# Three shared-expert blocks move behind the routed tiles, two dispatches into the shared expert, and padding rows are written ahead

## The chip, the cores and the metric

The kernel runs on one core of one Trainium2 chip. The metric is the device time of one execution in microseconds (us); a profiled execution gives a trace of the same program, with a span from the first to the last instruction. Engines: TensorE (PE; PEld is its weight load), VectorE (DVE), ScalarE (ACT), GpSimd (POOL) and SyncE (SP). SP, ACT and POOL also issue DMAs.

## The reference, cut to what matters

One transformer block in f32 on x of 2 x 2048 tokens of width 256: `x + attn(layernorm(x))`, then `x + moe(layernorm(x))`. The attention is linear, in chunks, with 16 heads. The mixture of experts is this:

```python
scores = sigmoid(xf @ w_router)                     # 4096 tokens, 32 experts
# 4 of 8 groups by the sum of their two best, then 6 experts by score + corr_bias
combine[t, e] = scores[t, e] for the 6 picked e, else 0
eo = (silu(xf @ gate_w[e]) * (xf @ up_w[e])) @ down_w[e]        # hidden width 176
routed = sum_e combine[:, e] * eo[e]
shared = (silu(xf @ sh_gate_w) * (xf @ sh_up_w)) @ sh_down_w    # hidden width 352
out = x + routed + shared
```

## The kernel before

The program is three blocks of engine code with a barrier of all engines between them.

*Stage A* (`phase_a`) goes over eight spans of 256 tokens of both batch rows: layernorm, attention, output, second layernorm, router scores. The order of each engine's work is written out by hand in `one_span`. A span's results go to DRAM: `x + attn` to `acc_d[1]`, the normalized rows transposed to `x2nT_d`. One span later DVE routes the tokens (`routing`: `add_bias`, `group_scores`, `pick_groups`, `pick_experts`, `find_rows`): for each token and each of its six experts it finds a row of `rows_d`, where expert e has a region of `REGION` = 4224 rows; `next_row` counts on. POOL then runs `dispatch` (L243): 24 indirect DMAs, each of which scatters 128 rows of 257 floats (256 values and the token's number) from `xp[p]` into `rows_d`, and at its end a wait that raises `dispatched`. The last step of `find_rows` writes `slots`, the rows that the scatter reads, so it waits for `dispatched` of the dispatch before (L218). In stage A POOL runs the dispatches of spans 0 to 6 and waits for all of them (L492). SP loads the experts' gate and up weights a piece per span, the next x, and stores the results.

*Stage B* (`phase_b`) is the shared expert on eight blocks of 512 tokens, named (i, s) from (0, 0) to (3, 1), and beside it the routing of the last span. For a block TensorE does three `gate_up` steps (8 matmuls each) and one `down` (24 matmuls); ACT takes the sigmoid of each step, DVE's `hidden` two products of it, and `take_output` copies the result, which SP stores in `acc_d[0]`. The block's columns come by `load` from `x2nT_d` into one of two buffers `xs`. ACT issues the load of all down weights `wd` (two DMAs of 2.8 MB) after its first two sigmoids. POOL runs the dispatch of span 7 and then 33 indirect DMAs that write 128 padding rows each behind the rows of every expert and at the end of `rows_d`; a padding row holds zeros and the number of a row past the tokens. DVE's `make_table` builds the list of 224 tiles (start row and expert), TensorE turns it, and `read_table` puts it where the sequencers read it. When scatters and padding have landed, SP loads the first four tiles.

*Stage C* (`phase_c`) goes over the 224 tiles of 128 rows, in rounds of eight: SP loads a tile's rows (`xe`), TensorE turns them, multiplies by the expert's gate and up weights, turns the hidden values and multiplies by `wd`; ACT and DVE stand between these; POOL adds the result to `acc_d[0]` or `acc_d[1]` in turn with an accumulating scatter (L1433), each after the add two before has landed. After the last add SP loads both sums of each block (`s0`, `s1`), DVE adds them, ACT stores the block to `out`: eight blocks, four buffers.

Semaphores order all of it; FREE marks a buffer's first use.

Of the kernel before, what the change touches and what calls it, by code (L numbers as in the profile page):

```python
# [9 lines left out]
I32 = mybir.dt.int32  # L10
# [33 lines left out]
SUMS = 4  # L44
FREE = 1
# [14 lines left out]
def moe_block_kernel(nc, x, wq, wk, wv, wo, fq1_w, fq1_b, fq2_w, fq2_b, fk1_w, fk1_b, fk2_w, fk2_b,  # L60
# [9 lines left out]
    with ExitStack() as ctx:  # L70
# [57 lines left out]
        xp = [[None] * B, [sb(f"xp1_{b}", [P, ST, ROW]) for b in range(B)]]  # L128
# [8 lines left out]
        zeroed = sem("zeroed")  # L137
        have = locals()
# [119 lines left out]
def phase_a(nc, ctx, sb, sem, sems, g):  # L258
# [9 lines left out]
    with ExitStack() as own:  # L268
# [58 lines left out]
        xp[0][:] = t2("xp0_", [P, ST, ROW])  # L327
# [51 lines left out]
        def _(sp):  # L379
# [58 lines left out]
            sp.wait_ge(zeroed, 32)  # L438
# [5 lines left out]
        def _(pool):  # L444
# [32 lines left out]
            link(pool.iota(first_i[:], pattern=[[REGION, E]], base=1, channel_multiplier=0))  # L477
# [586 lines left out]
def phase_b(nc, ctx, sb, sem, sems, g):  # L1064
# [4 lines left out]
    with ExitStack() as own:  # L1069
# [4 lines left out]
        pad_row = t1("pad_row", [P, ROW])  # L1074
        pad_slots = t1("pad_slots", [P, E + 1], U32)
        pad_f = t1("pad_f", [P, E + 1])
        jj_i = t1("jj_i", [P, 2], I32)
        jj = t1("jj", [P, 2])
        cnt = t1("cnt", [P, E])
# [11 lines left out]
        xe = [t1(f"xe{s}", [P, ROW]) for s in range(SLOTS)]  # L1091
# [7 lines left out]
        xs = [g["xs0"], t3("xs1", [P, KD, SP_TOK])]  # L1099
# [11 lines left out]
        pad_made = sem("pad_made")  # L1111
        padded = sem("padded")
# [9 lines left out]
        NSH = T // SP_TOK  # L1122
        STEPS = NSH // 2
# [8 lines left out]
        def _(sp):  # L1132
            def load(i, s):
                at = (2 * i + s) * SP_TOK
                sp.dma_start(xs[s][:], x2nT_d[:, :, bass.ds(at, SP_TOK)]).then_inc(xs_loaded[s], 16)

            def store(i, s):
                sp.wait_ge(ys_made[s], FREE + 2 * i + 2)
                sp.dma_start(acc_d[0][bass.ds((2 * i + s) * SP_TOK, SP_TOK), :].rearrange("(t p) d -> p t d", p=P),
                             ys[:]).then_inc(sh_stored[s], 16)  # L1140
# [11 lines left out]
            sp.wait_ge(padded, 16 * (E + 1))  # L1152
            for s in range(SLOTS):
                row = sp.value_load(table_i[0:1, 0, s:s + 1], min_val=0, max_val=NROWS - P)
                sp.dma_start(xe[s][:], rows_d[bass.ds(row, P), :]).then_inc(row_loaded[s], 16)
            store(STEPS - 1, 1)

        @block.scalar
        def _(act):
            act.wait_ge(g["sh_loaded"], 64)  # L1160

            def one_body(i, first):
                for s in range(2):
                    for n, (f0, fn) in enumerate(FT):
                        u = (3 * s + n) // 2
                        q = (3 * s + n) % 2
                        act.wait_ge(gate_ready[q], 3 * i + u + 1)
                        nc.scalar.activation(sig[q][0:fn, :], pb[0:fn, 2 * q, :], ACT.Sigmoid).then_inc(sig_made[q], 1)  # L1168
                        if first and s == 0 and n < 2:

                            act.wait_ge(xs_loaded[n], 16)
                            act.dma_start(wd[0:MH, :, n, :], g["down_w"][:, n * MH:(n + 1) * MH, :].rearrange(
                                "e p d -> p e d")).then_inc(down_loaded, 16)

            one_body(0, True)
            with act.Fori(1, STEPS) as i:
                one_body(i, False)
            act.wait_ge(down_loaded, 32)

        @block.gpsimd  # L1180
        def _(pool):
# [10 lines left out]
            link(pool.memset(pad_row[:], 0.0))  # L1192
            link(pool.iota(pad_row[:, D:ROW].bitcast(I32), pattern=[[0, 1]], base=T, channel_multiplier=1))
            link(pool.iota(jj_i[:], pattern=[[P, 2]], base=0, channel_multiplier=1))
            link(pool.memset(onesE[:], 1.0))
            dispatch(pool, R, NSPAN - 1, 1)
# [10 lines left out]
        def _(dve):  # L1207
# [8 lines left out]
            def make_table():  # L1216

                link(nc.vector.tensor_scalar(pad_f[:, 0:E], next_row[:], part_f[:, 0:1], -1.0, ALU.add, ALU.add))
                link(nc.vector.tensor_scalar(pad_f[:, E:E + 1], part_f[:], float(E * REGION), None, ALU.add))
                nc.vector.tensor_copy(pad_slots[:], pad_f[:]).then_inc(pad_made, 1)  # L1220

                dve.wait_ge(pool_step, 4)
                link(nc.vector.tensor_tensor(cnt[:], next_row[:], first_row[:], ALU.subtract))
                link(nc.vector.tensor_scalar(cnt_i[:], cnt[:], float(P - 1), None, ALU.add))
# [3 lines left out]
                link(nc.vector.tensor_copy(jj[:], jj_i[:]))  # L1228

                link(nc.vector.tensor_tensor(before[:], bc(tile_end[:], 1, 2), bc(jj[:], 2, E), ALU.is_le))  # L1230
                link(nc.vector.tensor_reduce(expert[:], before[:], AX_X, ALU.add))
                link(nc.vector.tensor_tensor(started[:], before[:], bc(tiles_of[:], 1, 2), ALU.mult))
                link(nc.vector.tensor_reduce(tile_at[:], started[:], AX_X, ALU.add))
                link(nc.vector.tensor_tensor(tile_at[:], jj[:], tile_at[:], ALU.subtract))
                link(nc.vector.tensor_scalar(inside[:], expert[:], float(E) - 0.5, float(P), ALU.is_lt, ALU.mult))
# [50 lines left out]
            hidden(0, 1, 2)  # L1286
            read_table()
            with dve.Fori(1, STEPS) as i:
                for s in range(2):
                    hidden(i, s, 0)  # L1290
                    take_output(*before_it(i, s))
                    for n in range(1, 3):
                        hidden(i, s, n)
            take_output(STEPS - 1, 1)

        @block.tensor
        def _(pe):
# [40 lines left out]
            with pe.Fori(1, STEPS) as i:  # L1338
                for s in range(2):
                    pe.wait_ge(xs_loaded[s], 16 * i + 16)  # L1340
                    gate_up(i, s, 0)
                    down(*before_it(i, s))
                    gate_up(i, s, 1)
                    gate_up(i, s, 2)
            down(STEPS - 1, 1)

        shared.close()  # L1347
        phase_c(nc, sb, sem, sems, g, wd, table_i, xe, row_loaded, pb, sh_stored, FREE + 16 * STEPS)


def phase_c(nc, sb, sem, sems, g, wd, table_i, xe, row_loaded, pb, sh_stored, all_stored):

    rows_d, acc_d, ident, wgu = (g[k] for k in ("rows_d", "acc_d", "ident", "wgu"))
    passed = g["passed"]
    out = g["out"].rearrange("b l d -> (b l) d")
    with ExitStack() as own:
        def ring(name, n, shape):
# [9 lines left out]

        room = wgu[:].rearrange("p e k c -> p (e k c)")[:, 0:2 * SUMS * 4 * D].rearrange(
            "p (n s t d) -> p n s t d", n=2, s=SUMS, t=4)
        s0, s1 = ([room[:, n, s, :, :] for s in range(SUMS)] for n in range(2))  # L1370

# [4 lines left out]
        sums_loaded, so_made, so_stored = (sems(n, SUMS) for n in ("sums_loaded", "so_made", "so_stored"))  # L1376
# [16 lines left out]
        with nc.Block() as block:  # L1393

            @block.sync
            def _(sp):
                def one_round(r, first):
                    for s in range(SLOTS if first else 0, UNROLL):
# [4 lines left out]
                        sp.dma_start(xe[z][:], rows_d[bass.ds(row, P), :]).then_inc(row_loaded[z], 16)  # L1403
# [6 lines left out]
                with sp.Fori(0, T // SP_TOK // SUMS) as i:  # L1410
                    for s in range(SUMS):

                        sp.wait_ge(so_stored[s], FREE + 16 * i)
                        for n, dst in enumerate((s0, s1)):
                            sp.dma_start(dst[s], acc_d[n][bass.ds((SUMS * i + s) * SP_TOK, SP_TOK), :].rearrange(  # L1415
                                "(t p) d -> p t d", p=P)).then_inc(sums_loaded[s], 16)
# [192 lines left out]
```

## Time and profile before

| | |
|---|---|
| time, median of 3 runs | 1216.92 us (1215.26 to 1225.17) |
| profiled execution: time, span | 1216.55 us, 1214.8 us |
| mean granted TensorE clock | 0.954 of full |
| busy: PE, PEld, DVE, ACT, POOL | 1066.7, 779.0, 574.3, 375.9, 574.9 us |
| DMA | 146.39 MB, 121 GB/s in the mean |
| tile adds on POOL (L1433) | 224, 1560 ns each |
| dispatch scatters on POOL (L250) | 192, 971 ns each |

Busy time is that of an engine's instructions; a wait is not busy. The time of an execution is a little longer than its span. A row of a timeline has the start, the duration, engine and line, what is written from what is read, the count and, in brackets, the idle time ahead of it with what ended it.

### The profile page before, as it was taken

The page shows a single profiled execution, that of the slowest core. Times are in us where ns is not written, and L with a number is a line of the kernel's source. Part 1 is how long each engine was busy: PE and PEld are TensorE (multiplying, and loading weights), DVE is VectorE, ACT ScalarE, POOL GpSimd, SP SyncE. Part 2 cuts the span into 40 slices and gives each one's busy share as a digit, 9 for nine tenths or more (in the row PEclk, how much of TensorE's full clock was granted, in tenths as well). Part 3 has the DMA queues.
Part 4 walks back from the last instruction along what each step waited for, and adds up shares of the span by engine and source line. Part 5 has one row for each costly group of instructions (what it writes and reads, how often), then busy time and mean ns, then how long its engine had stood idle before and what let it go on. Part 6 is the DMA issues. An engine that isn't in the chain of part 4 may idle for free.

```text
span 1214.8 us, 23940 instructions
## 1 busy us (share of the span) xinstructions
PE 1066.7 (88%) x6256; PEld 779.0 (64%) x6257; DVE 574.3 (47%) x1750; ACT 375.9 (31%) x1015; POOL 574.9 (47%) x481
## 2 busy tenths in 40 slices
PE   4999999999997086999899999999999999999940
PEld 3777777777774043455677777777777777777730
DVE  3546666757656043333344444444444444444422
ACT  1344544543552000110233333333333333333310
POOL 2000744744745516720266566556556665656540
PEclk9999999999998587999999999999999999999975
DMA  4112643643634267532366666666666666666659
GB/s 131 51 58 79 194 127 124 204 128 122 190 125 141 97 142 210 171 104 69 66 104 103 98 103 103 102 97 104 104 97 103 103 103 100 100 102 103 100 118 342
DMA packets 137381, 146.39 MB, mean 121 GB/s; under 512 B 13830, under 2 KB 128102, under 8 KB 137350
## 3 DMA queue, kind: packets, MB, share of 16 engines
q0 software_dynamic: 43056, 59.00, 27.6%
q1 hardware_dynamic: 83488, 75.95, 22.3%
q10 hardware_dynamic: 10806, 11.04, 3.4%
q8 instruction: 18, 0.29, 0.1%
q14 instruction: 13, 0.11, 0.0%
HBM read 69.93 MB, written 76.01 MB: 120 GB/s over the span
## 4 chain that ended last, share of the span: by engine, by line
PE 44%; DMA 5%; issue 2%; SPq 0%; DVE 0%; ACT 0%; POOL 0%; POOLq 0%; ACTq 0%; DVEq 0%
PE pb L1538 21%; PE pb L1548 16%; PE pb L1526 4%; PE pb L1558 4%; DMA acc_d<-ye,token 3%; DMA wgu<-acc_d 2%; DMA out<-wgu 1%; SPq L1415 0%; DVE wgu L1516 0%; POOL acc_d L1433 0%; ACT xeT L1447 0%; DVE ye L1487 0%; ACT sg L1460 0%; POOLq L157 0%; POOLq L156 0%
## 5 line engine op out<-in xcount | busy, mean ns | idle before, releaser
L1433 POOL DMA_INDIRECT acc_d<-ye,token x224 | 349.3, 1560 | 299.7 <-DVE ye L1487 124.9
L250 POOL DMA_INDIRECT rows_d<-xp,slots x192 | 186.4, 971 | 274.7 <-issue 168.9
L1538 PE MATMUL pb<-wgu,xeT 128*128 x896 | 304.8, 461 | 2.2 <-ACT xeT L1447 2.2
L1548 PE MATMUL pb<-wd,hT 88*128 x896 | 234.9, 384 | 10.5 <-issue 10.4
L1538 PEld LDWEIGHTS pb<-wgu,xeT 128*128 128x128 f32 x896 | 170.6, 191 | 63.4 <-issue 3.6
L1460 ACT ACTIVATE sg<-pb 128x177 f32<-128x177 f32 x224 | 71.7, 320 | 385.7 <-PE pb L1538 385.7
L1548 PEld LDWEIGHTS pb<-wd,hT 88*128 88x128 f32 x896 | 152.1, 190 | 31.8 <-issue 18.3
L1498 DVE COPY token<-xe 128x1 uint32<-128x1 uint32 x224 | 34.4, 154 | 263.5 <-ACT sg L1460 253.4
L881 PE MATMUL pg<-xnT,wqk 128*128 128x256 f32 x512 | 119.8, 386 | 0.2 <-ACT xnT L520 0.2
L1487 DVE COPY ye<-pb 128x256 f32<-128x256 f32 x224 | 95.1, 425 | 41.4 <-PE pb L1548 23.9
L881 PEld LDWEIGHTS pg<-xnT,wqk 128*128 128x128 f32 x512 | 96.1, 192 | 17.9 <-issue 5.2
L1526 PEld LDWEIGHTS pb<-ident,xe 128*128 128x128 f32 x448 | 62.6, 140 | 62.2 <-issue 38.1
L1502 DVE SCALAR_TENSOR_TENSOR h<-hg,sg,pb 128x176 f32<-128x176 f32 x224 | 89.1, 398 | 8.0
L721 DVE TENSOR_TENSOR sT<-pg,cmask 128x1024 f32<-128x1024 f32 x64 | 75.4, 1219 | 30.5 <-PE pg L916 27.8
L1447 ACT ACTIVATE xeT<-pb 128x256 f32<-128x256 f32 x224 | 86.1, 384 | 9.9 <-PE pb L1526 9.8
L1526 PE MATMUL pb<-ident,xe 128*128 128x128 f32 x448 | 85.5, 273 | 2.4 <-PEq L1347 2.4
L1558 PE MATMUL pb<-ident,h 128*88 128x128 f32 x448 | 85.5, 273 | 0.2 <-DVE h L1502 0.2
L1453 ACT ACTIVATE hT<-pb 88x256 f32<-88x256 f32 x224 | 83.0, 370 | 1.1 <-PE pb L1558 1.1
L1305 PE MATMUL pb<-xs,shg 128*128 128x512 f32 (+1 forms) x96 | 49.3, 638 | 38.5 <-POOLq L1183 27.0
L1499 DVE TENSOR_TENSOR hg<-pb,sg 128x176 f32<-128x176 f32 x224 | 74.0, 330 | 0.0
L1252 DVE TENSOR_TENSOR sig<-pb,sig 128x512 f32<-128x512 f32 (+1 forms) x24 | 16.5, 689 | 103.1 <-ACT sig L1168 102.9
L1168 ACT ACTIVATE sig<-pb 128x512 f32<-128x512 f32 (+1 forms) x24 | 14.2, 595 | 161.9 <-PE pb L1305 153.8
(191 smaller groups left out, 1118.7 us busy)
## 6 DMA issues: line engine op xcount, KB each, us to landing
xe<-rows_d SPq DMA_DIRECT2D x224, 128.5 KB, 2.4
wgu<-acc_d SPq DMA_DIRECT2D x16, 512.0 KB, 7.0
wgu<-in_L_ffn_gate_w SPq DMA_DIRECT2D x16, 352.0 KB
wgu<-in_L_ffn_up_w SPq DMA_DIRECT2D x16, 352.0 KB
wd<-in_L_ffn_down_w ACTq DMA_DIRECT2D x2, 2816.0 KB
xt<-in_L_attn_x SPq DMA_DIRECT2D x16, 256.0 KB, 2.9
xr<-in_L_attn_x SPq DMA_DIRECT2D x16, 256.0 KB, 4.3
acc_d<-x SPq DMA_DIRECT2D x16, 256.0 KB, 2.9
```

Of the source, the lines that this page charges most:

```text
L250: pool.indirect_dma_start(R["rows_d"][:, :], bass.IndirectOffsetOnAxis(ap=R["slots"][:, b * ST + t, k:k + 1], axis=0), R["xp"][p][b][:, t, ...
L721: nc.vector.tensor_tensor(sT[u % 2][:, f, :, :, :], pg[:, :, f * SPAN:(f + 1) * SPAN].rearrange("p r (a m) -> p r a m", m=P), bc(bc(cmask[ ...
L881: ins = nc.tensor.matmul(pg[:, bank(b, o), m * SPAN:(m + 1) * SPAN], wqk[:, 2 * (r // 2) + m, k, (r % 2) * P:(r % 2 + 1) * P], xnT[b][:, k ...
L1433: pool.indirect_dma_start(acc_d[s % 2][:, :], bass.IndirectOffsetOnAxis(ap=token[s][:], axis=0), ye[z][:], None, compute_op=ALU.add).then_ ...
L1447: nc.scalar.activation(xeT[p][:].rearrange("p k t -> p (k t)"), pb[:, p, 0:2 * P], ACT.Copy)\
L1453: nc.scalar.activation(hT[p][:].rearrange("p k t -> p (k t)"), pb[0:MH, 4 + p, 0:2 * P], ACT.Copy)\
L1487: nc.vector.tensor_copy(ye[z][:], pb[:, 6 + s % 2, 0:D]).then_inc(ye_made[s % 2], 1)
L1502: nc.vector.scalar_tensor_tensor(out=h[p][:], in0=hg[p][:], scalar=sg[p][:, M:M + 1], in1=pb[:, 2 + p, M + 1:WIDE], op0=ALU.mult, op1=ALU. ...
L1526: ins = nc.tensor.transpose(pb[:, p, k * P:(k + 1) * P], xe[z][:, k * P:(k + 1) * P], ident[:])
L1538: ins = nc.tensor.matmul(pb[:, 2 + p, 0:WIDE], xeT[p][:, k, :], wgu[:, bass.ds(e, 1), k, :].rearrange("p o c -> p (o c)"), start=(k == 0), ...
L1548: ins = nc.tensor.matmul(pb[:, 6 + p, 0:D], hT[p][:, k, :], wd[0:MH, bass.ds(e, 1), k, :].rearrange("p o d -> p (o d)"), start=(k == 0), s ...
L1558: ins = nc.tensor.transpose(pb[0:MH, 4 + p, k * P:(k + 1) * P], h[p][:, k * MH:(k + 1) * MH], ident[:])
```

## The change

Stage A runs only the dispatches of spans 0 to 5; those of spans 6 and 7 are issued by POOL in stage B. Both `xp` buffers therefore live on, and the four tile buffers `xe` lie in `xp[0]`. Each expert's rows begin 128 rows into its region; SP fills these 128 rows of four experts per span in stage A with the padding row, and POOL's 33 padding scatters are gone. The tiles of an expert are laid from its last row down, so that the last tile reaches into the padding below. Of the shared blocks five (`EARLY`) stay in stage B, written out without a loop, with the loads issued as soon as a buffer's last gate-up is done; DVE runs the routing of the last span earlier. Blocks (2,1), (3,0), (3,1) follow the tiles in stage C. Their rows of `acc_d[0]` are filled with zeros in stage A, and DVE adds their result to the two loaded sums. SP now also issues the stores to `out`; each of the eight blocks has sum buffers of its own.

```diff
@@ phase_a
+            def pad_regions(i):
+                few = E // NSPAN
+                sp.dma_start(g["rows_d"][bass.ds(i * (few * REGION), few * REGION), :].rearrange(
+                    "(e r) d -> r e d", r=REGION)[0:P], bc(pad_row[:], 1, few)).then_inc(g["padded"], 16)
             def one_span(i, input_left, last):
                 load_experts(i)
+                pad_regions(i)
                 if input_left:
                     next_input(i + 2)
...
+            late_rows = acc_d[0][(NBLK - LATE) * SP_TOK:T, :].rearrange("(t p) d -> p t d", p=P)
+            sp.dma_start(late_rows, bc(zeros[:], 1, LATE * SP_TOK // P)).then_inc(zeroed, 16)
+            sp.dma_start(g["rows_d"][E * REGION:NROWS, :], pad_row[:]).then_inc(g["padded"], 16)
             residual(0)
...
-            sp.wait_ge(zeroed, 32)
+            sp.wait_ge(zeroed, 48)
+            sp.wait_ge(g["padded"], 16 * (NSPAN + 1))
...
-            link(pool.iota(first_i[:], pattern=[[REGION, E]], base=1, channel_multiplier=0))
+            link(pool.iota(first_i[:], pattern=[[REGION, E]], base=P + 1, channel_multiplier=0))
+            link(pool.memset(pad_row[:], 0.0))
+            link(pool.iota(pad_row[:, D:ROW].bitcast(I32), pattern=[[0, 1]], base=T, channel_multiplier=1))
...
-            with pool.Fori(1, NSPAN - 1, 2) as i:
+            with pool.Fori(1, NSPAN - 3, 2) as i:
                 dispatch(pool, R, i, 1)
                 dispatch(pool, R, i + 1, 0)
+            dispatch(pool, R, NSPAN - 3, 1)
             for b in range(B):
-                pool.wait_ge(R["scattered"][b], 16 * ST * TOPK * (NSPAN - 1))
+                pool.wait_ge(R["scattered"][b], 16 * ST * TOPK * (NSPAN - 2))
@@ phase_b
-        xe = [t1(f"xe{s}", [P, ROW]) for s in range(SLOTS)]
+        xe = [g["route"]["xp"][0][s // ST][:, s % ST, :] for s in range(SLOTS)]
...
+            def load_after(i, s):
+                sp.wait_ge(gate_ready[s], 3 * (i - 1) + s + 2)
+                load(i, s)
...
             load(0, 1)
-            with sp.Fori(0, STEPS - 1) as i:
-                for s in range(2):
-                    store(i, s)
-                    load(i + 1, s)
-            store(STEPS - 1, 0)
+            load_after(1, 0)
+            store(0, 0)
+            load_after(1, 1)
+            store(0, 1)
+            load_after(2, 0)
+            store(1, 0)
             sp.wait_ge(table_ready, 1)
             for b in range(B):
                 sp.wait_ge(R["scattered"][b], 16 * ST * TOPK * NSPAN)
-            sp.wait_ge(padded, 16 * (E + 1))
...
-            store(STEPS - 1, 1)
+            load_after(2, 1)
+            store(1, 1)
+            load_after(3, 0)
+            store(2, 0)
...
+            dispatch(pool, R, NSPAN - 2, 0)
             dispatch(pool, R, NSPAN - 1, 1)
-            pool.wait_ge(pad_made, 1)
-            for e in range(E + 1):
-                pool.indirect_dma_start(rows_d[:, :], bass.IndirectOffsetOnAxis(ap=pad_slots[:, e:e + 1], axis=0),
-                                        pad_row[:], None).then_inc(padded, 16)
-            pool.wait_ge(padded, 16 * (E + 1))
...
-            hidden(0, 0, 0)
             add_bias()
             group_scores()
+            pick_groups()
+            hidden(0, 0, 0)
+            pick_experts()
             hidden(0, 0, 1)
-            pick_groups()
+            find_rows()
             hidden(0, 0, 2)
-            pick_experts()
             hidden(0, 1, 0)
-            find_rows()
+            make_table()
             take_output(0, 0)
             hidden(0, 1, 1)
-            make_table()
+            read_table()
             hidden(0, 1, 2)
-            read_table()
...
             for n in range(3):
                 gate_up(0, 0, n)
+            rank(nc, pe, R, pb[:, 6, :], NSPAN - 1)
             pe.wait_ge(xs_loaded[1], 16)
             gate_up(0, 1, 0)
-            rank(nc, pe, R, pb[:, 6, :], NSPAN - 1)
             down(0, 0)
             gate_up(0, 1, 1)
-            gate_up(0, 1, 2)
             pe.wait_ge(table_made, 1)
...
+            gate_up(0, 1, 2)
@@ phase_c, SP after the last add
+                for k in range(2):
+                    load_sums(k)
+                i, s = blocks[-1]
+                sp.wait_ge(gate_ready[s], 3 * (i - 1) + s + 2)
+                sp.dma_start(xs[s][:], x2nT_d[:, :, (2 * i + s) * SP_TOK:(2 * i + s + 1) * SP_TOK])\
+                  .then_inc(xs_loaded[s], 16)
+                for k in range(2, SUMS):
+                    load_sums(k)
+                for k in range(SUMS, NBLK):
+                    store_sum(k - SUMS)
+                    load_sums(k)
+                for k in range(NBLK - SUMS, NBLK):
+                    store_sum(k)
@@ phase_c, DVE after the last tile
+                for n in range(3):
+                    hidden(0, n)
+                hidden(1, 0)
+                whole_sum(0)
+                whole_sum(1)
+                hidden(1, 1)
+                whole_sum(2)
+                hidden(1, 2)
+                whole_sum(3)
+                hidden(2, 0)
+                whole_sum(4)
+                late_sum(0)
+                hidden(2, 1)
+                hidden(2, 2)
+                late_sum(1)
+                late_sum(2)
@@ phase_c, TensorE: in the last round, ahead of the last two tiles' down steps, and after it
+                        if s == UNROLL:
+                            late_gate_up(0, 0)
...
+                late_gate_up(0, 1)
+                late_gate_up(0, 2)
+                for m in range(1, len(blocks)):
+                    late_gate_up(m, 0)
+                    late_down(m - 1)
+                    late_gate_up(m, 1)
+                    late_gate_up(m, 2)
+                late_down(len(blocks) - 1)
```

`late_gate_up`, `late_down` and the late `hidden` are those of stage B on other PSUM banks. `whole_sum(k)` waits for both loads of block k and adds them in one step; `late_sum(m)` does the same and then adds the late result in two halves as TensorE makes them, and `store_sum` stores late blocks in two halves.

## Rows read from the trace of the kernel before

**Rows 1.** Stages: window, length, PE, PEld, DVE, ACT, POOL busy, clock, DMA, GB/s.
```profile
397.00:424.00 27.00, 0.15 (x1) 0.18 (x2) 0.00 (x0) 0.90 (x2) 14.68 (x16) 0.50 0.24 84
...
450.00:474.00 24.00, 12.73 (x37) 6.82 (x37) 8.18 (x26) 1.19 (x2) 18.21 (x20) 0.78 0.87 235
474.00:570.00 96.00, 92.84 (x281) 52.51 (x280) 29.81 (x44) 9.54 (x16) 36.65 (x38) 0.97 0.37 120
...
583.00:1167.00 584.00, 570.68 (x2688) 427.86 (x2688) 272.00 (x895) 195.09 (x672) 345.62 (x222) 1.00 0.62 100
...
1180.00:1215.00 35.00, 0.00 (x0) 0.00 (x0) 9.80 (x8) 0.00 (x0) 0.00 (x0) 0.50 1.00 341
```

**Rows 2.** Waits of SP's queue, 380 to 580 us: in total, times, longest.
```profile
SPq L268 <- PEq L268: 24.0, 1, 24.0
```

**Rows 3.** POOL in order of time, end of stage A and stage B.
```profile
386.00 0.97 POOL L250 DMA_INDIRECT rows_d<-xp,slots  x1 [10.17 <-DVE slots L219]
...
415.28 0.96 POOL L250 DMA_INDIRECT rows_d<-xp,slots  x1 [0.30 <-issue]
424.20 0.31 POOL L1192 MEMSET pad_row<- 128x257 f32 x1 [7.96 <-POOLq L268]
...
482.95 0.96 POOL L1200 DMA_INDIRECT rows_d<-pad_row,pad_slots  x1 [3.05 <-DMA rows_d<-xp,slots]
```

**Rows 4.** TensorE in order of time, from the end of stage A to stage C.
```profile
396.38 0.47 PE L1002 MATMUL pr<-ident,lgT 128*128 128x128 f32 x1 [0.39 <-ACT lgT L571]
423.85 3.75 PE L1305 MATMUL pb<-xs,shg 128*128 128x512 f32 x4 [27.00 <-POOLq L1183]
...
446.12 8.16 PE L1319 MATMUL pb<-shd,hs 128*128 128x256 f32 x24
...
473.01 3.78 PE L1305 MATMUL pb<-xs,shg 128*128 128x512 f32 x4 [8.33 <-DMA xs<-x2nT_d]
...
529.85 5.36 PE L1319 MATMUL pb<-shd,hs 128*128 128x256 f32 x24
535.04 1.88 PE L1305 MATMUL pb<-xs,shg 128*128 128x512 f32 x4
...
545.35 5.36 PE L1319 MATMUL pb<-shd,hs 128*128 128x256 f32 x24
...
575.58 5.43 PE L1319 MATMUL pb<-shd,hs 128*128 128x256 f32 x24 [2.17 <-issue]
583.37 0.41 PE L1526 MATMUL pb<-ident,xe 128*128 128x128 f32 x2 [2.35 <-PEq L1347]
```

**Rows 5.** POOL in order of time, start of the kernel.
```profile
5.69 0.31 POOL L473 MEMSET zeros<- 128x256 f32 x1
```

**Rows 6.** DMA, 449.5 to 474 us: a queue's packets, MB, share; an issue, landing.
```profile
q0 software_dynamic: 771, 2.12, 28.0%
...
xs<-x2nT_d SPq DMA_DIRECT2D x1, 512.0 KB, 16.4
```

**Rows 7.** DMA of the whole span: issues, KB each, median us to landing.
```profile
acc_d<-x SPq DMA_DIRECT2D x16, 256.0 KB, 2.9
...
xs<-x2nT_d SPq DMA_DIRECT2D x8, 512.0 KB, 5.3
```

**Rows 8.** DVE in order of time, stage B: a product of `hidden`.
```profile
446.30 0.69 DVE L1261 TENSOR_TENSOR hs<-pb,sig 128x512 f32<-128x512 f32 x1
```

**Rows 9.** TensorE in order of time, the last tiles.
```profile
1163.74 1.03 PE L1548 MATMUL pb<-wd,hT 88*128 x4
...
1165.22 1.94 PE L1548 MATMUL pb<-wd,hT 88*128 x8
```

**Rows 10.** SP in order of time, the tail.
```profile
1176.44 26.95 SPq L1415 DMA_DIRECT2D wgu<-acc_d  x16
```

**Rows 11.** POOL in order of time, adds of the last tiles.
```profile
1128.24 1.56 POOL L1433 DMA_INDIRECT acc_d<-ye,token  x1 [1.61 <-DVE ye L1487]
...
1163.98 1.56 POOL L1433 DMA_INDIRECT acc_d<-ye,token  x1 [1.16 <-DMA acc_d<-ye,token]
```

More of the change, by code:

```diff
@@ L44 @@
 SUMS = 4
+NBLK = T // SP_TOK
+LATE = 3
 FREE = 1
@@ L127, in moe_block_kernel @@
         cbias = sb("cbias", [P, E])
-        xp = [[None] * B, [sb(f"xp1_{b}", [P, ST, ROW]) for b in range(B)]]
+        xp = [[sb(f"xp{p}_{b}", [P, ST, ROW]) for b in range(B)] for p in range(2)]
         score_made = sem("score_made")
@@ L137, in moe_block_kernel @@
         zeroed = sem("zeroed")
+        padded = sem("padded")
         have = locals()
@@ L1121, in phase_b @@
         FT = [(0, P), (P, P), (2 * P, MS - 2 * P)]
-        NSH = T // SP_TOK
-        STEPS = NSH // 2
+        EARLY = [(n // 2, n % 2) for n in range(NBLK - LATE)]
         R = g["route"]
@@ L1160, in _ @@
             act.wait_ge(g["sh_loaded"], 64)
[L1162 to L1177, printed above, removed]
+            for i, s in EARLY:
+                for n, (f0, fn) in enumerate(FT):
+                    u = (3 * s + n) // 2
+                    q = (3 * s + n) % 2
+                    act.wait_ge(gate_ready[q], 3 * i + u + 1)
+                    nc.scalar.activation(sig[q][0:fn, :], pb[0:fn, 2 * q, :], ACT.Sigmoid).then_inc(sig_made[q], 1)
+                    if (i, s) == (0, 0) and n < 2:
+                        act.wait_ge(xs_loaded[n], 16)
+                        act.dma_start(wd[0:MH, :, n, :], g["down_w"][:, n * MH:(n + 1) * MH, :].rearrange(
+                            "e p d -> p e d")).then_inc(down_loaded, 16)
             act.wait_ge(down_loaded, 32)
@@ L1273, in _ @@
                 nc, dve, R, pb[:, 6, :], NSPAN - 1)
-            hidden(0, 0, 0)
             add_bias()
             group_scores()
+            pick_groups()
+            hidden(0, 0, 0)
+            pick_experts()
             hidden(0, 0, 1)
-            pick_groups()
+            find_rows()
             hidden(0, 0, 2)
-            pick_experts()
             hidden(0, 1, 0)
-            find_rows()
+            make_table()
             take_output(0, 0)
             hidden(0, 1, 1)
-            make_table()
+            read_table()
             hidden(0, 1, 2)
-            read_table()
[L1288 to L1294, printed above, removed]
+            for i, s in EARLY[2:]:
+                hidden(i, s, 0)
+                take_output(*before_it(i, s))
+                for n in range(1, 3):
+                    hidden(i, s, n)
+            take_output(*EARLY[-1])
         @block.tensor
@@ L1366, in phase_c, with piece @@
         token = [sb(f"token{s}", [P, 1], U32, own) for s in range(UNROLL)]
-        room = wgu[:].rearrange("p e k c -> p (e k c)")[:, 0:2 * SUMS * 4 * D].rearrange(
-            "p (n s t d) -> p n s t d", n=2, s=SUMS, t=4)
-        s0, s1 = ([room[:, n, s, :, :] for s in range(SUMS)] for n in range(2))
+        room = wgu[:].rearrange("p e k c -> p (e k c)")
+        taken_room = 0
+        def piece(n):
+            nonlocal taken_room
+            taken_room += n
+            return room[:, taken_room - n:taken_room]
+        s0, s1 = ([piece(4 * D).rearrange("p (t d) -> p t d", t=4) for _ in range(NBLK)] for _ in range(2))
+        sig = [piece(SP_TOK) for _ in range(2)]
+        hs = [[piece(SP_TOK) for _ in FT] for _ in blocks]
         added = sems("added", SLOTS)
@@ L1409, in _, with rows_of @@
                     sp.wait_ge(added[z], 16 * (NT // SLOTS))
[L1410 to L1416, printed above, removed]
+                def rows_of(dram, k, t0=0, t1=4):
+                    return dram[k * SP_TOK + t0 * P:k * SP_TOK + t1 * P, :].rearrange("(t p) d -> p t d", p=P)
@@ new lines, in load_sums, with store_sum @@
+                def load_sums(k):
+                    for n, dst in enumerate((s0, s1)):
+                        sp.dma_start(dst[k], rows_of(acc_d[n], k)).then_inc(sums_loaded[k % SUMS], 16)
+                def store_sum(k):
+                    if k < NBLK - LATE:
+                        sp.wait_ge(so_made, k + 1)
+                        sp.dma_start(rows_of(out, k), s0[k]).then_inc(so_stored, 16)
+                    else:
+                        for half in range(2):
+                            sp.wait_ge(so_made, NBLK - LATE + 2 * (k - (NBLK - LATE)) + half + 1)
+                            sp.dma_start(rows_of(out, k, 2 * half, 2 * half + 2), s0[k][:, 2 * half:2 * half + 2, :])\
+                              .then_inc(so_stored, 16)
@@ L1471, in _ @@
                 hidden_turned(ROUNDS - 1, UNROLL - 1)
-                with act.Fori(0, T // SP_TOK // SUMS) as i:
-                    for s in range(SUMS):
-                        act.wait_ge(so_made[s], i + 1)
-                        act.dma_start(out[bass.ds((SUMS * i + s) * SP_TOK, SP_TOK), :].rearrange(
-                            "(t p) d -> p t d", p=P), s0[s]).then_inc(so_stored[s], 16)
-                for s in range(SUMS):
-                    act.wait_ge(so_stored[s], FREE + 16 * (T // SP_TOK // SUMS))
+                for i, s in blocks:
+                    for n, (f0, fn) in enumerate(FT):
+                        q = (3 * s + n) % 2
+                        act.wait_ge(gate_ready[q], 3 * i + (3 * s + n) // 2 + 1)
+                        nc.scalar.activation(sig[q][0:fn, :], pb[0:fn, 2 * (1 - q), :], ACT.Sigmoid)\
+                          .then_inc(sig_made[q], 1)
             @block.vector
@@ L1512, in _, with hidden, add_accs, whole_sum @@
                     taken(ROUNDS - 1, s)
-                with dve.Fori(0, T // SP_TOK // SUMS) as i:
-                    for s in range(SUMS):
-                        dve.wait_ge(sums_loaded[s], 32 * i + 32)
-                        nc.vector.tensor_tensor(s0[s], s0[s], s1[s], ALU.add).then_inc(so_made[s], 1)
+                def hidden(m, n):
+                    i, s = blocks[m]
+                    f0, fn = FT[n]
+                    q = (3 * s + n) % 2
+                    turn = 3 * i + (3 * s + n) // 2 + 1
+                    dve.wait_ge(sig_made[q], turn)
+                    nc.vector.tensor_tensor(sig[q][0:fn, :], pb[0:fn, 2 * (1 - q), :], sig[q][0:fn, :], ALU.mult)\
+                      .then_inc(sgu_made[q], 1)
+                    dve.wait_ge(sgu_made[q], turn)
+                    nc.vector.tensor_tensor(hs[m][n][0:fn, :], pb[0:fn, 2 * (1 - q) + 1, :], sig[q][0:fn, :], ALU.mult)\
+                      .then_inc(hs_made[q], 1)
+                def add_accs(k):
+                    dve.wait_ge(sums_loaded[k % SUMS], 32 * (k // SUMS) + 32)
+                    return nc.vector.tensor_tensor(s0[k], s0[k], s1[k], ALU.add)
+                def whole_sum(k):
+                    add_accs(k).then_inc(so_made, 1)
+                def late_sum(m):
+                    i, s = blocks[m]
+                    k = 2 * i + s
+                    add_accs(k).then_inc(accs_added, 1)
+                    dve.wait_ge(accs_added, m + 1)
+                    for half in range(2):
+                        dve.wait_ge(late_y, 2 * m + half + 1)
+                        part = s0[k][:, 2 * half:2 * half + 2, :]
+                        nc.vector.tensor_tensor(part, pb[:, 4 + 2 * (m % 2) + half, :].rearrange("p (t d) -> p t d", t=2),
+                                                part, ALU.add).then_inc(so_made, 1)
+                for n in range(3):
[14 more added lines that the diff above has]
+                late_sum(2)
             @block.tensor
```

116 lines of the change are left out of this document (78 added, 38 removed).

## The prediction, made before the change was run

> **What bounds the kernel now.** I read the table of stages first, then the waits of SP's queue, then the order of time on each engine. The stages [rows 1]: attention to 397 us; a hole in which TensorE does 0.15 us of 27; the shared expert to 583; the 224 tiles to 1167, TensorE busy 571 of 584 us; and a tail to 1215 in which it does nothing while the DMA engines are full (1.00) at 341 GB/s. So the tiles are TensorE's own time, and hole and tail belong to others. SP's waits name the hole: SP stood 24.0 us at the barrier that ends stage A [rows 2]. POOL shows why [rows 3]: the scatter of span 6 was issued from 386.00 to 416.25 and POOL came free at 424.2, while TensorE's last work of the stage starts at 396.38 and the shared expert at 423.85 [rows 4]. In stage B TensorE is the bound (92.8 of 96 us from 474 on [rows 1]). POOL's 33 padding scatters start at 482.95 [rows 3] and, at 1.27 us each, end at 525, some 45 us before the first four tiles are loaded, behind a store that waits for a shared block. Removing them is worth nothing in itself today; it makes the path short enough for the rest.
>
> **The change, part by part.** All on the clock of the old trace.
>
> *Start of the kernel.* Two more links ahead of `consts_made`: a memset of 128x257 (0.31 us for 128x256 [rows 5]) and an iota of one column, less than that, with their waits 0.6 us, on everybody's path. Lost: **0.6**.
>
> *Stage A.* SP issues one zero fill of 1.57 MB at the start and 0.53 MB of padding per span; in its queue they stand ahead of the x loads, which are issued a span ahead of their use. Per span of 40 us that is 13 GB/s beside the 121 GB/s that the page has as its mean, and POOL had 10.17 us to spare between two dispatches [rows 3]. I take 0; bounds 0 to 5 us. With span 6's scatter gone POOL is free early, and SP, who arrives at 423.5 - 24.0 = 399.5 [rows 2], is the last. TensorE starts 0.4 later, at **399.9** for 423.85. SP's new wait on `padded` adds nothing: the last piece is issued at the start of the last span.
>
> *Stage B until the dispatch is through.* Here the hole comes back in part. DVE now runs the routing first and reaches `find_rows`, whose last step waits for `dispatched` of span 6, because it overwrites `slots`. Behind it on DVE stand `hidden(0,0,2)`, `hidden(0,1,0)` and the table; for `hidden(0,0,2)` waits TensorE's `down(0,0)`. TensorE itself gets four gate-up steps and the rank done, to about 415, and then waits. (From one down's start to the next is a block, 545.35 - 529.85 = 15.5 us; the down is 5.2 of it, and each of the three gate-up steps 3.44 [rows 4].) POOL's first scatter comes 1.4 us after TensorE's start, 401.3 (memset and iota, then its queue [rows 3]); 24 instructions 1.273 apart end at 431.6. For the landing there are two ends. After the old last dispatch POOL went on 3.05 us after it [rows 3]: 434.6. But then the `wd` load was nearly over; now `wd` (5.77 MB, issued behind the first two sigmoids) runs beside the whole scatter. In 449.5 to 474, where both ran, 20 instructions of 131.6 KB were issued, 2.63 MB, and 2.12 MB moved [rows 6], 87 GB/s; 3.16 MB at that are 36.3 us, 437.6, and I take **438.0**, nearest to this row. The far end is 446: the xs load in that window landed after 16.4 us [rows 6], 11 over its usual 5.3 [rows 7].
>
> The Trainium skill, DMA: Bandwidth & Descriptors, section Queues, rings and completion order, says that each DMA engine takes turns between its queues, packet by packet. Read as fair shares, that would leave the scatter, which asks for 103 GB/s, unhindered; the row has it 0.51 MB behind. By the rule the sum would be 3.4 us shorter.
>
> Then `slots`, and two DVE steps of 0.69 us [rows 8]: TensorE goes on at **440.0**, after a stall of 25 us. The old stage's longest, 8.33 us for xs [rows 4], goes: that load is issued right after the last gate-up that reads its buffer, near 411, and has until 456.
>
> *Stage B after it.* The first down is 8.0 us long, as it was after the smaller stall ahead of 446.12 (8.16, the end of it beside the next step [rows 4]): 448.0. Two gate-up steps and four transposes of the table (DVE has it by 446): 455.5. Three blocks of 15.5: 502.0. The last down waits 2.17 for its hidden part and runs 5.43 [rows 4]: 509.6. Tiles begin 2.36 later, as before: **512.0** for 583.37. The second dispatch hides: POOL issues it from 439 to 469, and SP wants its rows only after `store(1,0)`, near 482. Were that cover gone, each us there would count.
>
> So stages A and B give back 583.4 - 512.0 = **71.4 us**: 24.0 of hole, and 47.4 in stage B, where three blocks (46.5) go and the stalls stay about as long as they were.
>
> *The tiles.* The same instructions, 224 times; only the row numbers differ. 0, bounds -3 to +5 for loops laid out anew.
>
> *The tail.* TensorE ends the down of tile 221 at 1164.6 [rows 9]. Then one late gate-up 3.4, the two last tiles 2.0: 1170.0. Eight gate-ups and two downs, 8 x 3.44 + 2 x 5.2 = 37.9: 1207.9. Last down: 2.2 waiting, 5.2 running: 1215.3; the last half-add 0.7, as for a 128x512 step from PSUM [rows 8], and a store of 256 KB at 2.9 [rows 7]: 1219.1, where the old tail ended at 1214.8. Lost: **4.3**. The transfers nearly tie with it. They started at 1176.44 [rows 10]; a late gate-up ahead of the last two downs moves that to some 1177.4. Up to the last sum come eight pairs of loads of 1.05 MB, four stores and the moved xs load, 11.0 MB; at 341 GB/s [rows 1] that is 32.3 us and some 2 to land, 1211.7, when DVE wants it at 1212.8. Bounds of the tail: -2 (the last down's wait gone) to +13 beyond the 4.3 (rival 2).
>
> *Sum.* -71.4 + 0.6 + 4.3 = -66.5. The profiled execution took 1216.55 us (span 1214.8, 1.75 around it), 0.4 below the median of the runs shown: 1216.55 - 66.5 = **1150.1 us**.
>
> **The rivals.**
> 1. *The wd load does not hold the scatter back.* It lands 3.05 us after its last issue: 1147. For: the scatter starts 3 us ahead of wd. Against: rows 6. The fair-share rule of the page named above would give this.
> 2. *The tail goes to the DMA.* DVE runs in order, and a sum that waits for its two loads holds the hidden steps behind it, and so TensorE. At 235 GB/s, what the mixed queues moved in 450 to 474 [rows 1], 11.0 MB take 46.8 us; the last operands land at 1226, then some 2.6 of adds and 2.9 of store: 1231.7, 12.6 more than in the sum: 1163. Against: the old tail's transfers, of the same shapes, ran at 341.
> 3. *The scatter is starved further*, to 446: 1158. For: the xs load's 16.4 us.
> 4. *Stage A does not end earlier.* Some 5 us between the landing of the old scatter and POOL's freedom at 424.2 [rows 3] are not accounted for; if something else holds the barrier, 24 come back: 1174. Against: SP was there at 399.5, and from 397 on DVE does nothing and ACT 0.9 us [rows 1].
> 5. *Slower: the adds become the bound of the tiles.* POOL's add waits for the add two before into the same table. Seven such pairs take 1128.24 to 1163.98 [rows 11], 5.11 us each; TensorE needs 584 / 112 = 5.21 per pair of tiles. Past a cycle of 5.21 the adds decide, and past 5.21 + 66.5 / 112 = 5.80 the kernel is slower than before: 1217 and up. For: they are that near. Against: a tile still adds 128 rows of 1 KB into the same two tables, whichever end it is laid from.
>
> **How the numbers follow.** The forecast with its small terms, 1143 to 1156: 0.68, of which rival 1 is 0.17. Rival 2: 0.11. Rival 3: 0.10. Rival 4: 0.05. Rival 5: 0.03. Better than 1143: 0.03. The range 1142 to 1166 takes in 1 to 3 and leaves out 0.1 or a little more. One per cent, 12 us, is about what a measurement of this kernel can tell from no change; faster by more than that is everything but rival 5 and a stray: 0.96; within it 0.01, slower 0.03.
>
> **What would show it.** TensorE's first shared matmul near 400; POOL issuing 48 scatters in two bunches in stage B with a gap of some 7 us; DVE waiting at `slots` until near 438, with TensorE idle from 415 to 440; no wait for xs; the first tile matmul near 514; 20.7 us per eight tiles as now; in the tail TensorE without waits on sums, and a 256 KB store as the last transfer. I am wrong if TensorE in the tail waits for DVE behind a sum, if the scatter's landing comes outside 434 to 446, or if the spans of stage A grow under SP's extra writes.

## The result and the profile after

The changed kernel takes 1146.84 us (median of 4 runs, 1145.14 to 1149.08) against 1216.64 for the kernel before beside it: a ratio of 0.9418, 95% interval 0.9385 to 0.9451. The prediction was 1150.1 us, its range 1142 to 1166. The profiled execution took 1147.26 us, with a span of 1145.2.

The stages of the kernel after, in the columns of [rows 1]: stretch, length, busy time of PE, PEld, DVE, ACT and POOL with their instructions, granted clock, DMA share, GB/s.

```profile
397.00:414.00 17.00, 16.13 (x46) 6.96 (x46) 8.68 (x47) 1.51 (x4) 11.33 (x15) 0.84 0.60 169
414.00:438.00 24.00, 0.55 (x3) 0.06 (x1) 1.76 (x5) 1.08 (x2) 13.14 (x14) 0.61 0.81 238
438.00:509.70 71.70, 67.28 (x212) 40.51 (x212) 26.91 (x54) 6.55 (x11) 22.43 (x24) 0.96 0.44 130
509.70:1089.00 579.30, 567.59 (x2678) 426.16 (x2679) 270.71 (x892) 194.72 (x671) 343.29 (x221) 1.00 0.63 101
1089.00:1134.00 45.00, 43.58 (x132) 23.70 (x130) 21.56 (x31) 5.62 (x10) 5.94 (x4) 1.00 0.87 268
1134.00:1145.00 11.00, 7.12 (x24) 5.66 (x24) 5.58 (x7) 0.00 (x0) 0.00 (x0) 0.84 0.43 146
```

The hole of 27 us between stages A and B is gone, and a new one of 24 us stands inside stage B, with 0.55 us of matmuls and the DMA engines 0.81 busy. In the old tail TensorE did nothing and the DMA engines were full; now TensorE works 43.6 us of 45 in it.

TensorE in order of time, from the end of stage A to stage C (start, us, line, [idle before <- releaser]); it answers to [rows 4].

```profile
395.79 0.47 PE L1018 MATMUL pr<-ident,lgT 128*128 128x128 f32 x1 [0.39 <-ACT lgT L587]
397.87 3.75 PE L1316 MATMUL pb<-xs,shg 128*128 128x512 f32 x4 [1.60 <-POOLq L1199]
...
412.62 1.88 PE L1316 MATMUL pb<-xs,shu 128*128 128x512 f32 x4
437.95 8.09 PE L1330 MATMUL pb<-shd,hs 128*128 128x256 f32 x24 [23.45 <-DVE hs L1273]
...
456.61 5.36 PE L1330 MATMUL pb<-shd,hs 128*128 128x256 f32 x24
...
501.95 5.46 PE L1330 MATMUL pb<-shd,hs 128*128 128x256 f32 x24 [2.13 <-DVE hs L1273]
509.78 0.41 PE L1619 MATMUL pb<-ident,xp 128*128 128x128 f32 x2 [2.37 <-PEq L1357]
```

TensorE stands from 414.5 to 437.95, until DVE writes `hs`. DVE in the same stretch shows what DVE itself waited for:

```profile
436.12 0.18 DVE L222 TENSOR_SCALAR slots<-stop 128x32 uint32<-128x32 f32 x1 [23.75 <-POOLq L160]
...
437.20 0.69 DVE L1273 TENSOR_TENSOR hs<-pb,sig 96x512 f32<-96x512 f32 x1
```

And POOL shows the scatter behind that wait: 24 issues up to 430.0, then 7.20 us of waiting until `slots` is written, then the second bunch.

```profile
399.69 1.01 POOL L253 DMA_INDIRECT rows_d<-xp,slots  x1 [0.95 <-POOL cnt L1210]
...
429.04 0.97 POOL L253 DMA_INDIRECT rows_d<-xp,slots  x1 [0.30 <-issue]
437.21 0.97 POOL L253 DMA_INDIRECT rows_d<-xp,slots  x1 [7.20 <-DVE slots L222]
```

### The profile page after: what moved, and what is told of

Its sections match the earlier page's. It is cut to its first block, busy times and chain, and to the rows that moved or that the text cites. A ratio compares the mean times of both kernels' runs of the same rounds, so it can differ in the third digit from the quotient of the medians.

```text
span 1145.2 us, 23758 instructions
## 1 busy us (share of the span) xinstructions
PE 1061.7 (93%) x6256; PEld 778.2 (68%) x6257; DVE 574.0 (50%) x1750; ACT 375.8 (33%) x1015; POOL 542.8 (47%) x449
## 4 chain that ended last, share of the span: by engine, by line
PE 54%; issue 1%; ACT 0%; DVE 0%
PE pb L1631 23%; PE pb L1641 18%; PE pb L1619 4%; PE pb L1651 4%; PE pb L1670 3%; PE pb L1685 2%; ACT xeT L1498 0%; DVE wgu L1591 0%; ACT sg L1511 0%
## 5 line engine op out<-in xcount | busy, mean ns | idle before, releaser
L1548 DVE COPY token<-xp 128x1 uint32<-128x1 uint32 x224 | 34.4, 154 | 263.3 <-ACT sg L1511 255.3
L1619 PEld LDWEIGHTS pb<-ident,xp 128*128 128x128 f32 x448 | 62.5, 140 | 62.3 <-issue 38.1
L1619 PE MATMUL pb<-ident,xp 128*128 128x128 f32 x448 | 85.5, 273 | 2.4 <-PEq L1357 2.4
L1330 PE MATMUL pb<-shd,hs 128*128 128x256 f32 (+1 forms) x120 | 29.6, 407 | 25.6 <-DVE hs L1273 25.6
L1651 PEld LDWEIGHTS pb<-ident,h 128*88 128x88 f32 x448 | 51.8, 122 | 0.8 <-issue 0.7
L552 ACT ACTIVATE a<-pg,rep 128x256 f32<-128x256 f32 x64 | 30.1, 470 | 60.0 <-PE pg L897 59.6
```

Of the source, the lines that this page charges most:

```text
L1619: ins = nc.tensor.transpose(pb[:, p, k * P:(k + 1) * P], xe[z][:, k * P:(k + 1) * P], ident[:])
L1651: ins = nc.tensor.transpose(pb[0:MH, 4 + p, k * P:(k + 1) * P], h[p][:, k * MH:(k + 1) * MH], ident[:])
```

## The experiments

Each kernel's ratio is taken against runs of the kernel before on the same chip. The kernels ran on three chips, whose medians of the kernel before are 1215.80, 1215.88 and 1216.02 us, so their times are set beside each other here. Each experiment starts from the changed kernel unless said otherwise.

**Is the hole `slots` alone?** Two buffers for `slots`, so that `find_rows` doesn't wait for span 6's scatter:

```diff
-        slots = sb("slots", [P, NB, 8], U32)
+        slots = [sb(f"slots_{n}", [P, NB, 8], U32) for n in range(2)]
...
-            dve.wait_ge(R["dispatched"][b], FREE + j)
+            dve.wait_ge(R["dispatched"][b], FREE + j - early)
```

> The changed kernel with two slots buffers, so that the last find_rows need not wait for the dispatch of span 6. If the one slots buffer is what keeps TensorE idle in stage B, DVE goes on at 412 instead of 436; the next thing in the way is ACT, which is held until 420.7 by the issue of its second wd load, so TensorE's down(0,0) starts near 423 for 438: 15 us less, about 1132. If POOL's second dispatch or something else bounds the stage, less than 3 us change, 1144 to 1147.

Measured: 1135.12 us (1130.69 to 1139.51), ratio 0.9347 [0.9304, 0.9391], 11.7 us below the change by the medians; its profiled span is 15.0 us shorter than that of the change. `slots` was written at 413.83 after 0.22 us, and TensorE's first down came at 423.24 instead of 437.95. A wait of 7.5 us is left there. TensorE and ACT of this run:

```profile
423.24 7.66 PE L1330 MATMUL pb<-shd,hs 128*128 128x256 f32 x24 [7.50 <-DVE hs L1273]
```
```profile
408.47 0.60 ACT L1188 ACTIVATE sig<-pb 128x512 f32<-128x512 f32 x1 [2.77 <-PE pb L1316]
408.48 12.52 ACTq L1192 DMA_DIRECT2D wd<-in_L_ffn_down_w  x1
421.05 1.08 ACT L1188 ACTIVATE sig<-pb 96x512 f32<-96x512 f32 x2 [11.98 <-issue]
```

The hole had a second floor: ACT needed 12.52 us to issue the second half of `wd`, and its next sigmoid stood behind that. In the change the same issue took 13.40 us and was hidden behind the wait for `slots`.

**Is what is left the issue of wd?** The same, with `wd` in eight pieces of 0.7 MB, one behind each sigmoid:

```diff
-                    if (i, s) == (0, 0) and n < 2:
-
-                        act.wait_ge(xs_loaded[n], 16)
-                        act.dma_start(wd[0:MH, :, n, :], g["down_w"][:, n * MH:(n + 1) * MH, :].rearrange(
-                            "e p d -> p e d")).then_inc(down_loaded, 16)
+                    step = 3 * (2 * i + s) + n - 0
+                    if 0 <= step < 8:
+                        half, e0 = step % 2, 8 * (step // 2)
+                        act.dma_start(wd[0:MH, e0:e0 + 8, half, :],
...
```

> Two slots buffers, and wd loaded in eight pieces of 0.7 MB, one behind each of the first eight sigmoids, so that ACT is not held. By my theory TensorE then has no stall at the start of stage B: five blocks of 15.5 us from 398, two of low clock, end near 481; SP's first tile loads wait for the second scatter until 472 to 476, just in time. Tiles start near 485 for 510: 24 us less, about 1123. If the second scatter's landing is the bound instead, tiles start at 490 or later, 1128 or more.

Measured: 1125.76 us (1123.95 to 1127.54), ratio 0.9258 [0.9229, 0.9287], the fastest kernel of this study. An issue takes 0.30 us (the first 0.56), the first down follows the gate-ups without a stall, and stage C starts 24.0 us earlier than in the change:

```profile
416.66 5.46 PE L1331 MATMUL pb<-shd,hs 128*128 128x256 f32 x24
...
485.83 0.41 PE L1620 MATMUL pb<-ident,xp 128*128 128x128 f32 x2 [2.32 <-PEq L1358]
```

That it ended near 1126 and not lower: its tiles took 582.7 us from the first expert matmul to the start of the down of tile 221, against 576.8 in the change (511.50 to 1088.31). Part of it goes with the clock, 0.79 in the first 22.5 us of the tiles against 0.92; the cause of the rest isn't settled.

**Does wd hold the scatter back (rival 1)?** One buffer for `slots` as in the change, and the eight pieces only from the fifth sigmoid on, so that none is issued ahead of the scatter's landing (`step = 3 * (2 * i + s) + n - 4` in the edit above).

> The changed kernel with its one slots buffer, wd in eight pieces behind the fifth to twelfth sigmoid, that is, after the dispatch of span 6 has landed. If wd beside it is what makes the scatter land 6.1 us after its last issue, it lands about 3 after, and the kernel is 3 us faster, 1144. If the queue of 24 scatters alone does it, no change in the landing, 1147. If the wd load now comes too late for the first tile, slower by up to 10.

Measured: 1144.9 us (1143.36 to 1146.29), ratio 0.9424 [0.9396, 0.9452], not to be told from the change by its time. The trace tells it: stage B began 2.4 us later than in the change (400.24), and stage C 1.9 us earlier (507.85). POOL and DVE of this run:

```profile
402.06 1.01 POOL L253 DMA_INDIRECT rows_d<-xp,slots  x1 [0.95 <-POOL cnt L1211]
...
431.46 0.97 POOL L253 DMA_INDIRECT rows_d<-xp,slots  x1 [0.30 <-issue]
```
```profile
434.09 0.18 DVE L222 TENSOR_SCALAR slots<-stop 128x32 uint32<-128x32 f32 x1 [19.70 <-POOLq L160]
```

From the last issue's end to `slots` it is 434.09 - 432.43 = 1.7 us; with `wd` beside it 436.12 - 430.01 = 6.1. From first issue to `slots`: 32.0 against 36.4; in four other runs with `wd` in two loads beside the scatter, and DVE waiting at `slots` for it, it is 36.2 to 36.5. So the load costs the scatter 4.4 us.

**Does the tail hang on its transfers (rival 2)?** The loads of `acc_d[1]` left out, the first sum added to itself:

```diff
-                    for n, dst in enumerate((s0, s1)):
-                        sp.dma_start(dst[k], rows_of(acc_d[n], k)).then_inc(sums_loaded[k % SUMS], 16)
+                    sp.dma_start(s0[k], rows_of(acc_d[0], k)).then_inc(sums_loaded[k % SUMS], 16)
...
-                    return nc.vector.tensor_tensor(s0[k], s0[k], s1[k], ALU.add)
+                    return nc.vector.tensor_tensor(s0[k], s0[k], s0[k], ALU.add)
```

> The changed kernel, whose tail loads only one of the two sums of each block (the loads of acc_d[1] are left out, and DVE adds the first to itself). 4.2 of 13.1 MB less. If TensorE bounds the tail, at most 1 us is gained: 1146. If the transfers bound it, as they did before the change, up to 12 us: 1135.

Measured: 1147.15 us (1145.21 to 1150.32), ratio 0.9443 [0.9411, 0.9476]: no gain. The same 33 us of the tail in the change and then in this run, in the columns of the stages:

```profile
1101.00:1134.00 33.00, 31.58 (x98) 17.76 (x96) 17.26 (x22) 4.16 (x7) 0.00 (x0) 1.00 1.04 349
```
```profile
1101.00:1134.00 33.00, 32.66 (x100) 18.09 (x98) 16.69 (x21) 3.88 (x7) 0.00 (x0) 1.00 0.77 241
```

In the change the DMA engines are as full as in the old tail, 349 GB/s, and still it is TensorE that sets the end: with nearly a third of the traffic gone the end doesn't move.

**What is the moved dispatch worth without the rest?** The kernel before with span 6's dispatch in stage B, its own padding, its own order of DVE and all eight blocks ahead of the tiles:

```diff
-            with pool.Fori(1, NSPAN - 1, 2) as i:
+            with pool.Fori(1, NSPAN - 3, 2) as i:
...
+            dispatch(pool, R, NSPAN - 3, 1)
...
+            dispatch(pool, R, NSPAN - 2, 0)
```

> The kernel before with one part of the change: the dispatch of span 6 runs in stage B instead of A; padding scatters, all eight blocks in stage B and the order of DVE stay as they were. My theory: stage B starts near 398 for 424, but DVE waits for the dispatch at slots until 436; in the old order two hidden steps more stand ahead of that wait, so TensorE stalls less, and the old 8 us wait for xs lies in the same time. 24 us faster than before, about 1193. If the hole only moves from one side of the barrier to the other, 0 to 5 us faster, 1212 to 1217.

Measured: 1198.18 us (1193.06 to 1199.85), ratio 0.9837 [0.9787, 0.9887]: 17.6 us, not 24. The ratio's interval reaches from 14 to 26 us, so it is the trace that shows the miss, and not the time. I had taken it that the longer stage would hide the load of `xs`. TensorE waited 10.11 us for it, in this kernel:

```profile
442.97 1.01 PE L1337 MATMUL pb<-ident,table 128*1 128x128 f32 x4 [6.44 <-DVE cnt L1242]
454.09 3.77 PE L1306 MATMUL pb<-xs,shg 128*128 128x512 f32 x4 [10.11 <-DMA xs<-x2nT_d]
```

SP issued that load at 438.04, behind the store of the first block's result (437.44). DVE copied this result only at 435.98, after its wait at `slots`. The next run puts the load ahead of that store, as the change does:

```diff
             load(0, 1)
-            with sp.Fori(0, STEPS - 1) as i:
+            sp.wait_ge(gate_ready[0], 2)
+            load(1, 0)
+            store(0, 0)
+            store(0, 1)
+            load(1, 1)
+            with sp.Fori(1, STEPS - 1) as i:
```

> The kernel before with span 6's dispatch in the shared expert, as only_dispatch_moved, and with SP's first xs load of the loop, (1,0), issued as soon as TensorE has read that buffer for the last time, ahead of the store that waits for ys. In only_dispatch_moved SP issued it at 438.04, behind that store, and TensorE waited 10.11 us for it at 454.09. Theory, the order of SP's queue made that wait: the load goes out near 413, the wait is gone, 1198.2 - 10 = about 1188, at most 1190. Rival, beside the wd load and two scatters any xs load comes late and TensorE's next wait grows by as much: 1198 as before, with a wait for DMA or DVE of 8 us or more left between 443 and 460. If the earlier load takes turns with the scatter and pushes its landing (435.4 there) back, part comes back: 1190 to 1195.

Measured: 1187.76 us (1187.48 to 1188.05), ratio 0.9766 [0.9726, 0.9806]. The wait for `xs` is gone:

```profile
442.51 1.01 PE L1342 MATMUL pb<-ident,table 128*1 128x128 f32 x4 [4.56 <-DVE cnt L1247]
443.31 3.02 PE L1311 MATMUL pb<-xs,shg 128*128 128x512 f32 x4
...
447.89 5.36 PE L1325 MATMUL pb<-shd,hs 128*128 128x256 f32 x24
```

By the medians the order of SP's queue is worth 10.4 us in this kernel, and stage B is 10.0 us shorter in the traces (396.68 to 553.30 against 397.24 to 563.84). The change has this order too, which its title doesn't name; what it is worth inside the change was not run by itself.

This trace shows one thing more. It has the old order of DVE, with two hidden steps ahead of the wait at `slots`, and TensorE reaches its second down 51.2 us after the start of stage B (447.89). In the change it takes 58.7 us (456.61) for the same steps, though `slots` comes as late in both. So moving the routing ahead of the hidden steps on DVE seems to cost the change some 7.5 us while that wait stands; no run tests it alone.

**What is the padding ahead of time worth?** The change with 33 padding scatters behind the last dispatch again (they write the padding's values once more), and SP waiting for them ahead of the first tile loads:

```diff
...
+            for e in range(E + 1):
+                pool.indirect_dma_start(rows_d[:, :], bass.IndirectOffsetOnAxis(ap=again_slots[:, e:e + 1], axis=0),
+                                        again_row[:], None).then_inc(again, 16)
+            pool.wait_ge(again, 16 * (E + 1))
...
+            sp.wait_ge(again, 16 * (E + 1))
```

> The changed kernel with 33 padding scatters added again on POOL behind the last dispatch (they write the same padding rows once more), and SP's tile loads waiting for them. I said that removing them was worth nothing before the change but makes the path short enough after it: POOL ends near 515 instead of 467, the first tile rows and behind them SP's last two stores come late, tiles start near 529 for 510: 19 us slower than the changed kernel, about 1166. If padding is hidden here as it was before, 1147.

Measured: 1168.07 us (1166.11 to 1168.77), ratio 0.9605 [0.9561, 0.965]: 21 us slower than the change. POOL and TensorE:

```profile
471.29 1.00 POOL L1221 DMA_INDIRECT rows_d<-again_row,again_slots  x1 [0.28 <-POOL again_slots L1219]
...
512.15 0.97 POOL L1221 DMA_INDIRECT rows_d<-again_row,again_slots  x1 [0.30 <-issue]
```
```profile
529.13 0.66 PE L1630 MATMUL pb<-ident,xp 128*128 128x128 f32 x2 [18.71 <-PEq L1368]
```

In the kernel before these scatters were hidden ([rows 3]: issues from 482.95 on, stage C at 583). With three blocks fewer ahead of the tiles they are the last to be ready. Part of the price is SP's queue behind them: SP issued the first tile loads at 516.53 and the last two stores of stage B after those. DVE's copy of the last block waited 23.56 us, until 526.84, for the store ahead of it, and the last store went out at 528.15, just ahead of the tiles. So the 21 us are what the padding costs with SP's queue in this order.

## Why the prediction was right, and which of its terms missed

It forecast the end of the span at 1214.8 - 66.5 = 1148.3, and the trace has 1145.2. The error of -3.1 us is made of four parts: the start of stage B -2.6, stage B -0.2, the tiles -1.8, the tail +1.5. (The prediction's own terms for the end of the tail, 1215.3 + 0.7 + 2.9, give 1218.9 and not 1219.1; its sum is 0.2 us too long by that.)

*Start of stage B:* TensorE began at 397.87, where 399.9 + 0.6 was forecast. The 0.6 for the constants is there (POOL's last memset at 10.41 instead of 9.83). SP's zero fills and padding cost stage A nothing. That it ended 1.2 us earlier than forecast comes from two steps at its head, before and then after:

```profile
18.62 5.23 PE L845 MATMUL pg<-sq,sT 128*128 128x128 f32 x32 [2.87 <-DVE kT L688]
28.28 8.86 PE L881 MATMUL pg<-xnT,wqk 128*128 128x256 f32 x32 [0.25 <-ACT xnT L520]
```
```profile
19.19 5.47 PE L861 MATMUL pg<-sq,sT 128*128 128x128 f32 x32 [2.87 <-DVE kT L704]
29.09 7.17 PE L897 MATMUL pg<-xnT,wqk 128*128 128x256 f32 x32 [0.25 <-ACT xnT L536]
```

Together they took 14.1 us before, 12.6 in this execution, and 13.6 to 14.3 in the five other runs with this stage A. There its last matmul started at 396.7 to 397.4, around the 397.0 forecast. So these 1.2 us are luck of this one execution. The second step goes with the clock: 0.80 was granted over it before (28.3 to 37.0), 1.00 here (29.1 to 36.2). The first does not: it took 5.47 us at 0.68 here and 6.4 us or more at 1.00 in four of the five others, so what decides is open. The other 1.4 are the barrier. From 385 to 400, with no dispatch of a span beside them, the last two stores of `x2nT` landed in 2.4 us (median) and not 4.0; that this is the reason was not tested. Rival 4 fell: nothing else held the barrier.

*The hole inside stage B* came as forecast: first issue to `slots` 36.4 us (36.7 forecast), from there to TensorE 1.8 (2.0). The row of 87 GB/s [rows 6] was the right one to price it by: 3.16 MB in 36.4 us are 87 GB/s again. Rival 1 is refuted here: with `wd` moved away the scatter landed 4.4 us sooner, near the 3.4 that the prediction put between the two. The Trainium skill (DMA: Bandwidth & Descriptors, Queues, rings and completion order) says that each DMA engine takes turns between its queues by the packet. Read as fair shares, that would have given rival 1; the 4.4 us decide against that reading. Rival 3 (446) fell too. What I did not see is that ACT stood almost as long, issuing `wd`; it cost nothing only because DVE waited longer.

*Stage B after the hole:* resumed to stage C in 71.8 us (72.0), its first down 8.09 us long (8.0), no wait for `xs`, and the second dispatch was through when SP came to the tile loads at 480.35 (482).

*Tiles:* 576.8 us against 578.6 before, a small gain where I put 0. Other runs of the changed tile code took 576.5 to 582.7, so this is the spread of the stretch and I read nothing into it. Rival 5 fell: TensorE was busy 567.6 of 579.3 us, and POOL's adds did not stretch the tiles.

*Tail:* 56.9 us from the start of tile 221's down, 55.4 forecast, 51.1 before. TensorE ran through, as forecast, up to its last down. That one took 7.12 us:

```profile
1130.70 1.88 PE L1670 MATMUL pb<-xs,shu 128*96 128x512 f32 x4
1134.75 7.12 PE L1685 MATMUL pb<-shd,wgu 128*128 128x256 f32 x24 [2.17 <-issue]
```

5.2 was the forecast. The run with half the sum loads had the same wait of 2.17 us and took 5.43; its tail was 55.2 us. So the term that was mis-sized in the tail is this one step, 1.9 us too short, and it goes with the clock: 0.76 over the step, a mean of the two levels of 1.2 and 2.4 GHz, where the other run has 1.00, the level of 2.4 GHz. This is luck too. Rival 2 fell, though the first part of it came: DVE waited for sums twice, without TensorE noticing, and the transfers ran at 349 GB/s and not at 235.

```profile
1110.68 1.22 DVE L1578 TENSOR_TENSOR wgu<-wgu 128x1024 f32<-128x1024 f32 x1 [2.44 <-DMA wgu<-acc_d]
...
1126.09 1.23 DVE L1578 TENSOR_TENSOR wgu<-wgu 128x1024 f32<-128x1024 f32 x1 [2.36 <-DMA wgu<-acc_d]
```

The parts can now be added up. The dispatch moved, with SP's first load of the loop ahead of the store, gives 1216.0 - 1187.8 = 28 us. All the rest of the change gives 41 more: three blocks behind the tiles, padding written ahead, and the new orders of DVE and SP. In the traces stage B gets 44.7 us shorter by it and the tail 5.0 longer. Of these parts only the padding was run by itself: with it back on POOL, 21 of the 41 are lost again.

## What to carry to other kernels

When work is taken out of a stage, ask what was hidden under it: here the padding scatters, the `xs` load behind a store and the issue of `wd` are worth 9 to 21 us on the path once the cover is thinner, and the change met two of the three. A stall that moves from a barrier to a buffer is still a stall: one more copy of a 16 KB list of rows removed 12 us of it by the medians, 15 in the traces. Where two waits end near each other, as DVE's at 436 and ACT's at 421, removing the later one gives only the distance between them.

## What the runs showed of the hardware

- The second of two loads of 2.8 MB that ACT issued held ACT's sequencer for 8.67 us in the kernel before, where no dispatch ran beside it, and for 11.2 to 14.3 us in six runs where one did; the first took 0.55 or 0.56. In eight pieces of 0.7 MB, one per sigmoid, the first issue took 0.56 us and the others 0.30, but for one of 0.90.
- The last down of the shared expert, behind the same wait of 2.1 to 2.2 us, took 5.43 to 5.46 us in ten places of these runs and 7.09 to 7.12 in five others. The granted clock over it was 1.00 in the one case and 0.76 in the other. That is 1.7 us of luck in any one of these profiles; why the clock fell in some isn't settled.
